# The last eight of sixteen normed tiles transposed by DMA instead of TensorE in an attention and spectral-FFN layer

**Profile.** The page is one execution under the profiler, slowest core; times in us unless marked ns, Lnnn a source line. Parts: engine busy times, 40 slices in busy tenths (PEclk is TensorE's granted clock), DMA queues, the critical chain, the costliest instruction groups (busy, mean ns, idle before and its releaser), DMA issues.

```text
span 862.8 us, 12646 instructions; the slowest of 8 cores (857.5 to 862.8 us)
## 1 busy us (share of the span) xinstructions
PE 807.8 (94%) x3737; PEld 345.1 (40%) x3737; DVE 536.9 (62%) x512; ACT 576.8 (67%) x594; POOL 209.2 (24%) x339
## 2 busy tenths in 40 slices
PE   0999999997599999999999999999999999999885
PEld 0454444442244344334443444444444444444331
DVE  3353699885683346456666665766666576566674
ACT  2344000006399699898888988989888898888412
POOL 3242100100000022612222332223422224221343
PEclk9999999999699999999999999999999999999988
DMA  9593954443630000160201020110210011211033
GB/s 204 139 192 72 161 108 80 79 74 88 213 128 1 1 1 2 49 98 11 64 25 38 25 62 25 37 38 25 58 41 25 26 38 41 36 47 38 24 109 111
DMA packets 65093, 56.84 MB, mean 66 GB/s; under 512 B 52227, under 2 KB 54404, under 8 KB 64004
## 3 DMA queue, kind: packets, MB, share of 16 engines
q1 hardware_dynamic: 59478, 47.26, 20.6%
q0 software_dynamic: 5552, 8.78, 7.0%
HBM read 43.85 MB, written 8.39 MB: 61 GB/s over the span
## 4 chain that ended last, share of the span: by engine, by line
PE 90%; DMA 5%; DVE 2%; issue 1%; ACT 1%; POOL 0%; SPq 0%; DVEq 0%; POOLq 0%; ACTq 0%
PE psA L613 27%; PE psB L632 25%; PE psB L544 10%; PE psA L544 8%; PE psB L685 5%; PE psB L657 5%; PE psB L456 4%; DMA W<-wvt 3%; PE psA L685 1%; PE psA L657 1%; PE psB L689 1%; DMA x1g<-wim 1%; PE psB L458 1%; PE psA L561 1%; DVE rec L832 0%
## 5 line engine op out<-in xcount | busy, mean ns | idle before, releaser
L976 ACT ACTIVATE xs<-psA 128x1024 bf16<-128x1024 f32 x512 | 515.9, 1025 | 188.1 <-PE psA L613 176.2
L832 DVE RECIPROCAL rec<-psB 64x512 f32<-64x512 f32 x64 | 214.7, 3355 | 155.2 <-PE psB L632 154.4
L613 PE MATMUL psA<-hr,U 128*128 128x512 bf16 x1024 | 306.3, 381 | 2.0 <-ACT xs L976 1.0
L632 PE MATMUL psB<-xs,U 128*128 128x512 bf16 x1024 | 306.0, 380 | 0.0
L632 PEld LDWEIGHTS psB<-xs,U 128*128 128x128 bf16 x1024 | 100.0, 98 | 122.4 <-issue 3.0
L613 PEld LDWEIGHTS psA<-hr,U 128*128 128x128 bf16 x1024 | 89.7, 97 | 139.7 <-issue 57.1
L544 PE MATMUL psB<-W,U 128*128 128x512 bf16 x432 | 97.6, 382 | 0.7 <-DMA W<-wvt 0.7
L324 POOL TENSOR_SCALAR vv<-mv 128x1 f32<-128x1 f32 x64 | 16.7, 261 | 333.3 <-DVE mv L736 333.0
L347 POOL COPY hr<-U 64x512 bf16<-64x512 bf16 x64 | 39.4, 616 | 215.2 <-PE psA L613 136.0
L544 PE MATMUL psA<-W,U 128*128 128x512 bf16 x336 | 74.8, 379 | 0.0
L657 PE MATMUL psB<-W 128*128 128x512 bf16 x224 | 72.0, 379 | 0.1
(11 more groups left out here) (129 smaller groups left out, 542.2 us busy)
## 6 DMA issues: line engine op xcount, KB each, us to landing
xs<-x SPq DMA_DIRECT2D x32, 512.0 KB, 4.4
out<-x1g SPq DMA_DIRECT2D x15, 512.0 KB, 2.7
xs<-wrm SPq DMA_DIRECT2D x4, 1024.0 KB, 7.8
x1g<-wim SPq DMA_DIRECT2D x4, 1024.0 KB, 6.3
W<-wvt POOLq DMA_DIRECT2D x2, 1024.0 KB, 24.3
W<-wkpt POOLq DMA_DIRECT2D x1, 2048.0 KB, 26.7
W<-wqpt POOLq DMA_DIRECT2D x1, 2048.0 KB, 18.2
W<-wot POOLq DMA_DIRECT2D x1, 2048.0 KB, 17.0
```

Of the source, the lines that this page charges most:

```text
L613: ins = e.matmul(ps[:, 512 * k:512 * k + 512], U1[:, T * (h // 2) + 128 * kt:T * (h // 2) + 128 * kt + 128], qz[:, QG * (hc % NB):QG * (hc ...
L632: ins = e.matmul(pv, U2[:, o:o + 128], PT[:, 1024 * (i % NB) + 512 * k:1024 * (i % NB) + 512 * k + 512], start=(kt == 0), stop=(kt == NT - 1))
L832: e.reciprocal(rec[o:o + 64, :], pv[l:l + 64, :]).then_inc(v_rc, 1)
L976: e.activation(slot(PT, i, NB), pss_of(i), AF.Exp, scale=0.125).then_inc(a_exp, 1)
```

**Timings so far.**

| | before |
|---|---|
| median of 3 runs | 864.82 us (864.8 to 865.49) |
| profiled execution, its time | 864.39 us |
| its span, slowest core | 862.8 us (cores 857.5 to 862.8) |
| PE busy | 807.8 us (94%) |
| ACT, DVE, POOL busy | 576.8, 536.9, 209.2 us |
| chain that ended last | PE 90%, DMA 5%, DVE 2% |

**Reference program.**

```python
def attn(x, Wq, Wk, Wv, Wo):            # rope over 64-wide heads, 16 heads
    q, k, v = [(x @ W.T).reshape(b, t, NH, DH) for W in (Wq, Wk, Wv)]
    q, k = _apply_rope(q, cos, sin), _apply_rope(k, cos, sin)
    att = softmax(einsum('bhqd,bhkd->bhqk', q, k) * DH ** -0.5)
    return einsum('bhqk,bhkd->bhqd', att, v).reshape(b, t, c) @ Wo.T

def ffn(x, w_freq_real, w_freq_imag, bias):
    y = real(ifft(fft(x) @ complex(w_freq_real, w_freq_imag)))
    return y + bias

x = x + layernorm(attn(layernorm(x)))
x = x + layernorm(ffn(layernorm(x)))
```

**Modification.**

`NPT = 8` is new. For tiles 8 to 15 TensorE no longer transposes and VectorE no longer copies; SyncE issues a DMA transpose from `hs` into `U0`, on the queue that also loads x. The projection of these tiles, the reuse of the `hs` buffers and GpSimd's reuse of that space wait for the new semaphores `d_hT`.

```diff
+    d_hT = [S(f"d_hT{i}") for i in range(NB)]
...
+    NPT = 8
...
+        def to_hT(g):
+            e.wait_ge(a_h, g + 1)
+            e.dma_start(out=U0[:].rearrange("p (c t) -> p c t", t=T)[:, :, 128 * g:128 * g + 128],
+                        in_=slot(hs, g, NB).rearrange("p (c j) -> p c j", j=128),
+                        transpose=True).then_inc(d_hT[g % NB], 16)
         for g in range(NT):
             xload1(g)
             if g == 0:
                 e.dma_start(out=idb[:], in_=id_h[:]).then_inc(d_id, 16)
+            if g - NB >= NPT:
+                to_hT(g - NB)
+        for g in range(NT - NB, NT):
+            to_hT(g)
         for g in range(NT):
             to_rT(g, U1, g)
...
-        e.wait_ge(t_tr, NT)
+        for i in range(NB):
+            e.wait_ge(d_hT[i], 16 * ((NT - NPT) // NB))
...
         for g in range(3, NT):
-            if g + 1 < NT:
+            if g + 1 < NPT:
                 to_hT(g + 1)
-            e.wait_ge(v_hT, g + 1)
+            if g < NPT:
+                e.wait_ge(v_hT, g + 1)
+            else:
+                e.wait_ge(d_hT[g % NB], 16 * ((g - NPT) // NB + 1))
             e.wait_ge(a_vev, g - 2)
             proj(psv_of(g), g, W0).then_inc(t_vp, 1)
...
         for g in range(NT):
-            hT_out(g)
+            if g < NPT:
+                hT_out(g)
             if g + 2 < NT:
                 ln_hoist(g + 2)
...
             e.wait_ge(g_nmr, g + 1)
-            if g >= NB:
+            if NB <= g < NB + NPT:
                 e.wait_ge(t_tr, g - NB + 1)
+            elif g >= NB:
+                e.wait_ge(d_hT[g % NB], 16 * ((g - NB - NPT) // NB + 1))
             e.activation(slot(hs, g, NB), slot(xs, g, NB), AF.Identity, bias=sl1(nmr, g),
                          scale=sl1(rstd, g)).then_inc(a_h, 1)
```

**Predicted.** TensorE was taken to bound the V pass, with the added work on the DMA queue. About 8 us of stall at tile 8 plus 3.5 us of further stalls less 3.6 us saved gave +8 us, 872.8 us, range 867.5 to 879.5.

**Outcome.** Slower: a run takes 1.5% more time than it did.

| | before | after |
|---|---|---|
| median | 865.01 us | 878.3 us |
| ratio to before, 95% interval | | 1.0152 (1.0132 to 1.0172) |
| span of the slowest core | 862.8 us | 876.4 us |
| PE busy | 807.8 us | 807.7 us |
| PE idle before line 544 / 557, psB, by DMA | 0.7 us (load of wv) | 14.8 us (transpose, `U<-hr`) |

The kernel became 13.3 us slower. Executions in which the cores of a die ran disturbed are left out throughout.

The account below looks back on a forecast made before the run.

Parts of the forecast that it names:

- the direction: The whole kernel: slower than before, chance 0.86, against 0.10 for faster and 0.04 for the same.
- The saving: V pass: eight transpose groups of 0.45 us leave TensorE, 3.6 us, and eight evictions leave VectorE.
- The stall at tile 8: V pass: TensorE waits 7 to 9 us for tile 8's transpose, queued behind x tile 12's load, landing at 63 to 65 us.
- Further stalls of 2 to 5 us at tiles 9 to 11: V pass: these tiles each wait for an x load and a transpose on a shared queue until wk is in.
- K and Q hand the shift on: After the V pass: K and Q follow TensorE, so the whole shift, about +8 us, reaches the kernel's end.
- The other side: V pass: transposes slip past the loads, landing within two to three tiles of lead; only 3.6 us remain, 861.2 us; faster 0.10.

**Why the direction was right and the size too small.**

The main cause: the kernel became 13.3 us slower (865.01 to 878.3 us) because the transpose of tile 8, the first one moved to the DMA queue, ran beside the loads on GpSimd's queue, 2 MB of wk and the small cos and sin tables behind it, and landed 19.8 us after its issue, so that TensorE stood 15.0 us (core 7; 12.8 to 15.5 us over the eight cores). With these loaded only after the transposes, and nothing else changed, it landed after 5.1 us and TensorE waited 0.2 us for it (0.2 to 2.7 us for all eight transposes, over the eight cores). That kernel still took 874.18 us, since its K pass then had to wait 8.2 us for wk.

- **The saving was right.** Eight transpose groups of 0.45 us, 3.6 us, were forecast to leave TensorE. With no GpSimd load beside the transposes the V pass did get shorter: from tile 7's transposes to its end it took 37.0 us on core 7, against 38.7 us before: the 3.6 us less 1.6 us of short waits for transposes and 0.3 us of small gaps.
- **The stall at tile 8 was right in place, partly right in cause, and half its size.** The forecast was that the transpose stands behind the load of x tile 12, which the load of wk slows, would be free of it at about 61.5 us, and land at 63 to 65 us, a stall of 7 to 9 us. The x load did land by 61.2 us. But the transpose then took 9.7 us more, to 70.9 us, where 1.5 to 3.5 us had been estimated, a term that no row shows; the runs showed 3.0 us at the least, with nothing but transposes on the two queues. That is the term that was mis-sized: the load of wk held back not only the x load but the transpose itself. The rows at hand had shown transposes beside the load of wq taking 6.2 to 12.6 us; the estimate gave no reason for going below them, and with them the landing comes out at 67.7 to 74.1 us. From 61 to 64 us the two queues passed 244 and 243 packets, but 0.50 and 0.06 MB, and a transpose is made of 1056 packets of about 250 bytes. At 243 packets in 3 us these would take 13 us, my estimate from the counts; it took 9.7 us after the x load, with 71 packets under 512 bytes passed before, from 58 to 61 us, and 489 packets of the transpose and the next x load from 68 to 71 us, where the loads end. That the counts are what set its time was not tested, since no run changed the size of the packets. What the runs do show is that the transpose landed when the loads did: in four kernels with different places of the loads and of the transposes, the first transpose landed 0.1 to 1.0 us after the last load on GpSimd's queue.
- **A slip in the reading of the rows.** The group of transposes at 55.71 us, just ahead of tile 8's projection, is tile 9's. Without the groups of tiles 8 and 9 TensorE wants tile 8 at about 55.3 us and not at 55.71 us; the 0.45 us change little.
- **Further stalls of 2 to 5 us at tiles 9 to 11 did not come.** TensorE waited once, for tile 8. By the time it had gone through that tile, the loads on GpSimd's queue were over and tile 9's transpose was in (issued at 57.1 us, landed 16.0 us later, at 73.1 us).
- **The clock was left out of the sum.** During the 15 us the granted clock fell from 1.00 to 0.50, and the 32 matmuls behind the stall, at 0.72 in the mean, took 9.81 us instead of 7.07 us: 2.7 us.
- **The sum, corrected:** 15.0 + 2.7 - 3.6 = 14.1 us on core 7, against 8 + 3.5 - 3.6 = 8 us forecast; the kernel's median moved by 13.3 us. It was partly luck that the time stayed within the stated range of 867.5 to 879.5 us: the 3.5 us of further stalls that did not come nearly cancel the 2.7 us of the clock that the sum lacked, and what is left of the miss is the 7 us by which the stall at tile 8 was too small. The forecast that K and Q hand the shift on held: on core 7 the K pass starts 15.1 us and attention (at 212.05 instead of 196.97 us) 15.1 us later, 0.7 us of which came from the start of the V pass. At the end of that core's span the difference is 13.6 us; where the last 1.5 us came back was not traced.
- **The other side, transposes slipping past the loads and only the saving left,** did not happen in any run. Issuing the transposes ahead of the x loads on their own queue changed the stall only from 15.0 to 13.4 us, so the place behind the x load was a small part. Loading wk two tiles earlier brought the kernel to 869.97 us, with a stall of 6.6 us, since the loads on GpSimd's queue still ended only at 61.1 us. The same move left the kernel with TensorE transposes unchanged, at 865.42 us.
- **Fewer tiles did not make it pay.** With only the last four tiles by DMA the kernel took 868.61 us, 1.0044 of before: tile 12's transpose still met the end of the same loads, and TensorE waited 4.2 us.

**What to carry to other kernels.**

Before work goes from an engine to a DMA queue, look at what the other queues carry in that stretch: here a DMA of small packets beside a load of larger ones landed 0.1 to 1.0 us after the load and the tables behind it, though it moved an eighth of the bytes of wk. Compare the packets of the two queues and not only their bytes (here 244 and 243 packets, 0.50 and 0.06 MB, in 3 us), and give the first transfer of a chain the lead that its landing times show (19.8 us from issue beside the loads, 5.1 us without), or move the load. The long gaps of TensorE cost more than their length here: behind gaps of 4.2 to 15.0 us the matmuls took 2.2 to 2.9 us longer, at a mean granted clock of 0.54 to 0.76, and behind a gap of 1.3 us, where the clock stayed at 1.00, no longer. Where a change opens such a gap, add that loss to it.

**What was not expected of the hardware.**

- The two queues passed nearly equal counts of packets, not of bytes: 243 packets of a transpose moved 0.06 MB in 3 us beside 244 of the loads, where 130 packets of x had moved 0.47 MB beside 132 of the same loads.
- A DMA transpose of 128 x 1024 in bf16 took 3.0 to 3.1 us with nothing but transposes on the two queues (issued from 80.1 to 90.2 us), 5.1 us behind an x load with no load on GpSimd's queue, and 19.8 us behind an x load beside the load of wk.
- The load was not slower beside the transposes. wk took 26.7 us before and 22.6 us after on the same core, 24.1 to 27.0 us and 20.2 to 22.6 us over the eight. From 61 to 64 us wk and the tables got 0.50 MB through beside the transpose, and 0.27 MB beside an x load; that this is why wk came in sooner was not tested.
